# Attention on one core: squares moved to ScalarE, and a new order of transfers, splits, exponentials, sums and small operations in a step

**Trace summary.** The page is one execution under the profiler, slowest core; times in us unless marked ns, Lnnn a source line. Parts: engine busy times, 40 slices in busy tenths (PEclk is TensorE's granted clock), DMA queues, the critical chain, the costliest instruction groups (busy, mean ns, idle before and its releaser), DMA issues. The chain is left out here.

```text
span 3846.5 us, 82732 instructions
## 1 busy us (share of the span) xinstructions
PE 3316.2 (86%) x22408; PEld 3143.2 (82%) x22408; DVE 2471.2 (64%) x6787; ACT 1880.4 (49%) x3584; POOL 1997.2 (52%) x1719
## 2 busy tenths in 40 slices
PE   7689999999999999999999999999999985875264
PEld 5489999989999999999999999999999984764254
DVE  7567777777777777777777777777777763554122
ACT  5445555555555555555555555555555552221132
POOL 1465555555555555555555555555555532264686
PEclk9899999999999999999999999999999997887687
DMA  3312222222222222222222222222222217230488
GB/s 122 133 65 71 70 71 78 71 76 80 70 70 70 73 76 71 75 70 70 70 72 77 71 70 70 70 70 70 75 76 70 70 50 172 64 68 12 109 197 198
DMA packets 299195, 315.43 MB, mean 82 GB/s; under 512 B 132976, under 2 KB 250608, under 8 KB 298736
## 3 DMA queue, kind: packets, MB, share of 16 engines
q1 hardware_dynamic: 282608, 296.64, 26.0%
q0 software_dynamic: 16384, 16.89, 2.5%
HBM read 261.43 MB, written 52.04 MB: 81 GB/s over the span
## 5 line engine op out<-in xcount | busy, mean ns | idle before, releaser
L672 POOL TENSOR_TENSOR attn_k_sq<-attn_kT_raw 128x416 f32<-128x416 f32 (+1 forms) x512 | 484.6, 947 | 782.7 <-ACT attn_kT_raw L742 605.3
L1006 PE MATMUL attn_o_ps<-attn_pT,attn_v_hi 128*128 128x256 f32 (+1 forms) x3328 | 653.7, 288 | 92.9 <-DVE attn_oT L852 91.4
L769 ACT ACTIVATE attn_pT<-attn_pT 128x512 fp32r<-128x512 f32 (+1 forms) x896 | 504.6, 563 | 441.3 <-PE attn_pT L989 435.0
L1006 PEld LDWEIGHTS attn_o_ps<-attn_pT,attn_v_hi 128*128 128x128 f32 (+1 forms) x3328 | 560.8, 191 | 117.0 <-DVE attn_pT L882 87.0
L867 DVE CUSTOM_DVE_ANT_0 attn_probs<-attn_s,attn_krb 128x416 f32<-128x416 f32 (+1 forms) x1024 | 576.7, 563 | 88.3 <-PE attn_s L975 83.9
L731 ACT ACTIVATE attn_probs<-attn_probs,attn_shift,attn_rqb 128x801 f32<-128x801 f32 (+1 forms) x512 | 540.3, 1055 | 146.1 <-DVE attn_shift L908 138.4
L882 DVE TENSOR_TENSOR attn_pT<-attn_pT 128x512 fp32r<-128x512 f32 (+1 forms) x896 | 570.1, 636 | 58.7 <-ACT attn_pT L769 50.2
L686 POOL TENSOR_TENSOR attn_k_r<-attn_k_ms,attn_neg_half 128x13 f32<-128x13 f32 x128 | 310.9, 2429 | 563.8 <-DVE attn_k_ms L815 563.8
L753 ACT ACTIVATE attn_v_hi<-attn_v 128x512 fp32r<-128x512 f32 (+1 forms) x448 | 253.8, 567 | 601.8 <-PE attn_v L953 593.1
L831 DVE TENSOR_TENSOR attn_v_lo<-attn_v,attn_v_hi 128x512 fp32r<-128x512 f32 (+1 forms) x448 | 291.0, 650 | 377.0 <-ACT attn_v_hi L753 375.5
L989 PE MATMUL attn_pT<-attn_ident,attn_probs 128*128 128x128 f32 (+1 forms) x3328 | 514.6, 274 | 0.0
(11 more groups left out here) (199 smaller groups left out, 6569.1 us busy)
## 6 DMA issues: line engine op xcount, KB each, us to landing
attn_krb<-scratch_krow SPq DMA_DIRECT2D x256, 416.0 KB, 5.0
attn_c_raw<-ctxT SPq DMA_DIRECT2D x32, 1602.0 KB, 7.1
scratch_qT<-query_qw SPq DMA_DIRECT2D x16, 1024.0 KB, 4.4
attn_q_raw<-scratch_qT SPq DMA_DIRECT2D x32, 512.0 KB, 3.3
attn_rden_b<-scratch_rden SPq DMA_DIRECT2D x128, 128.0 KB, 4.6
scratch_oT<-attn_oT SPq DMA_DIRECT2D x128, 128.0 KB, 1.7
rec_oT<-scratch_oT SPq DMA_DIRECT2D x32, 512.0 KB, 7.0
scratch_krow<-attn_k_rT SPq DMA_DIRECT2D x512, 1.6 KB
```

The source lines that it names most:

```text
L672: pool.tensor_tensor(k_sq[:, g % 2, 0:z - a], kT_raw[:, g % 2, 0:z - a], kT_raw[:, g % 2, 0:z - a], ALU.mult).then_inc(k_squared, 1)
L769: act.activation(pT[:rows, bank, 0:n, 0], pT_ps[bank][:rows, 0:n], ACT.Copy).then_inc(pT_hi_ready, 1)
L1006: last = pe.matmul(o_ps[:], v[:n, hh // 2, t, head], pT[:n, bank, i, low], start=t == 0 and n3 == 0, stop=t == NT - 1 and n3 == 2)
```

**Timings so far.**

- median of three runs: 3860.17 us
- the profiled execution, its time and its span: 3848.29 us, 3846.5 us
- TensorE matmul busy: 3316.2 us (86%)
- VectorE busy: 2471.2 us (64%)
- ScalarE busy: 1880.4 us (49%)
- GpSimd busy: 1997.2 us (52%)
- mean granted TensorE clock: 0.944
- TensorE busy from 2000 to 2500 us: 468.21 of 500 us

**Reference program.**

```python
q = (hidden_states @ Wq).reshape(B, S, N_HEADS, HEAD_DIM)
k = (encoder_hidden_states @ Wk).reshape(B, S_enc, N_KV_HEADS, HEAD_DIM)
v = (encoder_hidden_states @ Wv).reshape(B, S_enc, N_KV_HEADS, HEAD_DIM)
q = rms_norm(q, q_norm_w)
k = rms_norm(k, k_norm_w)
k = jnp.repeat(k, groups, axis=2)
v = jnp.repeat(v, groups, axis=2)
scores = jnp.einsum('bqhd,bkhd->bhqk', q, k) * scale
probs = jax.nn.softmax(scores, axis=-1)
out = jnp.einsum('bhqk,bkhd->bqhd', probs, v)
out = out.reshape(B, S, N_HEADS * HEAD_DIM)
return out @ Wo
```

**Patch.** The squares of a key chunk are made by ScalarE from the PSUM bank, where GpSimd made them from the SBUF copy; the next projection waits for both readings. Key chunk 1 moves from slot 3 to 2; the sums of all four chunks are made in the step that projects them. The last of four exponentials moves into the next step's slot 0, and the denominators to slot 1. In slot 0 TensorE projects values ahead of the product with the values. The context is loaded from ScalarE's queue and split over two heads; the inverse denominators' transfers come ahead of the norms'. Every engine's loop has the hint for its back edge. The diff, without blank lines:

```diff
@@ -385,14 +385,19 @@
     SCORES = {0: [(0, 0), (1, 0)], 1: [(0, 1), (1, 1)], 2: [(0, 2), (0, 3)], 3: [(1, 2), (1, 3)]}
     COMPLETE = {2: 0, 3: 1}
     HALVES = bounds(KEYS, KEYS // 2 + 1)
-    EXPS = {3: (0, 0), 4: (1, 0), 5: (0, 1), 6: (1, 1)}
-    NE = len(EXPS)
+    EXPS = {3: (0, 0), 4: (1, 0), 6: (0, 1)}
+    LATE_EXP = (1, 1)
+    NE = len(EXPS) + 1
     ORDER = [c for s in sorted(SCORES) for c in SCORES[s]]
-    KEY_AT = {1: 0, 3: 1, 4: 2, 5: 3}
+    KEY_AT = {1: 0, 2: 1, 4: 2, 5: 3}
     VALUE_AT = [{0: 0, 2: 1, 4: 2, 6: 3}, {0: 4, 2: 5, 4: 6}]
-    SUM_AT = {3: 0, 5: 1, 6: 2}
+    SUM_AT = {3: 0, 4: 1, 5: 2, 6: 3}
+    SPLIT_AT = {(1, 2): 0, (1, 6): 1, (2, 0): 2, (2, 1): 3}
     SLOTS_OF = [1 + max(i for i, s in enumerate(SLOTS) if TILES[s[0]][0] < z) for _, z in CHUNKS]
@@ -515,7 +520,7 @@
             step(0, 0, True, False, True, True)
             for h in range(1, KH):
                 step(0, h, True, True, True, True)
-            with eng.Fori(1, B - 1) as b:
+            with nc.Fori(1, B - 1, engines=[eng.engine], hint_back_edge=True) as b:
                 for h in range(KH):
                     step(b, h, True, True, True, True)
             for h in range(KH):
@@ -529,7 +534,7 @@
         def next_context(b, h):
-            return h == 1 and not (isinstance(b, int) and b == B - 1)
+            return not (isinstance(b, int) and b in (-1, B - 1))
         def turned(b, h, j):
@@ -563,21 +568,12 @@
                 sp.dma_start(w_raw[n], w.rearrange("(c p) e -> p c e", p=P)).then_inc(w_loaded, 16)
             sp.dma_start(rq[:], d["rq"]).then_inc(w_loaded, 16)
-            def load_context(b):
-                wait_from(sp, c_hi_ready, b * NC)
-                wait_from(sp, c_lo_ready, b * NC)
-                waits_here(sp, passed)
-                sp.dma_start(c_raw[:], d["ctxT"][bass.ds(b, 1)].rearrange("a c p k -> (a p) c k")
-                             ).then_inc(c_loaded, 16)
             def load_queries(b):
                 wait_from(sp, q_lo_ready, b * KH)
                 waits_here(sp, passed)
                 sp.dma_start(q_raw[:].rearrange("p h r -> p (h r)"),
                              d["qT"][bass.ds(b, 1)].rearrange("a p h s -> (a p) (h s)")).then_inc(q_loaded, 16)
-            load_context(0)
             load_queries(0)
             def before_this(b, h):
@@ -585,11 +581,6 @@
                 return (h - 1) % KH, b if h > 0 else b - 1
             def step(b, h, scores, values, project, norm):
-                if scores and not (isinstance(b, int) and b == B - 1):
-                    if h == 0:
-                        load_context(b + 1)
-                    if h == 1:
-                        load_queries(b + 1)
                 hh, bb = before_this(b, h)
                 if values:
@@ -598,6 +589,13 @@
                     with nc.allow_non_contiguous_dma("256 numbers, a column each of two"):
                         sp.dma_start(d["rden"][bass.ds(bb * KH + hh, 1)].rearrange("u q p -> p (u q)"),
                                      rden[:, hh % 2]).then_inc(rden_stored, 16)
+                    sp.wait_ge(rden_stored, at(b, h, -1, 16, 16))
+                    waits_here(sp, passed)
+                    wait_from(sp, o_ready, at(b, h, -1, 1, -1))
+                    waits_here(sp, passed)
+                    sp.dma_start(rden_b[:, hh % 2], d["rden"][bass.ds(bb * KH + hh, 1)].rearrange(
+                        "u q p -> u (q p)").broadcast_to([P, ROWS])).then_inc(rden_b_ready[hh % 2], 16)
                 if norm:
                     sp.wait_ge(k_r_turned, at(b, h, 1, 1, 1))
@@ -605,15 +603,6 @@
                     for r in range(Q32):
                         sp.dma_start(d["krow"][bass.ds(b * KH + (h + 1), 1), :, r, :].rearrange("u t e -> (u t) e"),
                                      k_rT[r * 32:r * 32 + NT]).then_inc(k_r_stored, 16)
-                if values:
-                    sp.wait_ge(rden_stored, at(b, h, -1, 16, 16))
-                    waits_here(sp, passed)
-                    wait_from(sp, o_ready, at(b, h, -1, 1, -1))
-                    waits_here(sp, passed)
-                    sp.dma_start(rden_b[:, hh % 2], d["rden"][bass.ds(bb * KH + hh, 1)].rearrange(
-                        "u q p -> u (q p)").broadcast_to([P, ROWS])).then_inc(rden_b_ready[hh % 2], 16)
-                if norm:
                     sp.wait_ge(k_r_stored, at(b, h, 1, 16 * Q32, 16 * Q32))
                     waits_here(sp, passed)
                     row = d["krow"][bass.ds(b * KH + (h + 1), 1)].rearrange("u t r e -> u (t r e)")
@@ -630,6 +619,8 @@
                     waits_here(sp, passed)
                     sp.dma_start(d["oT"][bass.ds(bb, 1), :, hh * QPK:(hh + 1) * QPK, :].rearrange(
                         "a p h s -> (a p) (h s)"), oT[:, hh % 2]).then_inc(o_stored[hh % 2], 16)
+                if scores and h == 0 and not (isinstance(b, int) and b == B - 1):
+                    load_queries(b + 1)
             pipeline(sp, step)
             for stored in o_stored:
@@ -662,15 +653,6 @@
                 pool.wait_ge(q_hi_ready, at(b, h, 0, 1, 1))
                 pool.tensor_tensor(q_lo[:, h], q_raw[:, h], q_hi[:, h], ALU.subtract).then_inc(q_lo_ready, 1)
-            def squares(b, h, g):
-                a, z = CHUNKS[g]
-                pool.wait_ge(kT_raw_ready, at(b, h, 2, NC, g + 1))
-                wait_from(pool, k_summed, at(b, h, 2, NC, g - 1))
-                pool.tensor_tensor(k_sq[:, g % 2, 0:z - a], kT_raw[:, g % 2, 0:z - a], kT_raw[:, g % 2, 0:z - a],
-                                   ALU.mult).then_inc(k_squared, 1)
             def split_keys(b, h, g):
@@ -695,27 +677,35 @@
                     if norm and j == 1:
                         inverse_norms(b, h)
                     if project and j in KEY_AT:
-                        squares(b, h, KEY_AT[j])
                         split_keys(b, h, KEY_AT[j])
-                    if project and j in KEY_AT and next_context(b, h):
-                        split_context(b + 1, KEY_AT[j])
+                    if (h, j) in SPLIT_AT and next_context(b, h):
+                        split_context(b + 1, SPLIT_AT[h, j])
                 queries_after(b, h, scores, split_queries)
             pipeline(pool, step)
         @block.scalar
         def _(act):
+            def load_context(b):
+                wait_from(act, c_hi_ready, b * NC)
+                wait_from(act, c_lo_ready, b * NC)
+                waits_here(act, passed)
+                act.dma_start(c_raw[:], d["ctxT"][bass.ds(b, 1)].rearrange("a c p k -> (a p) c k")
+                              ).then_inc(c_loaded, 16)
+            load_context(0)
             act.wait_ge(w_loaded, 48)
             for raw, hi in zip(w_raw, (wk_hi, wv_hi)):
                 act.activation(hi[:], raw, ACT.Copy).then_inc(w_hi_ready, 1)
-            def split_context(b, h, g):
+            def split_context(b, g):
                 a, z = CHUNKS[g]
                 act.wait_ge(c_loaded, b * 16 + 16)
-                if h == 1:
-                    act.wait_ge(kT_ready, at(b - 1, h, 2, NC, g + 1))
+                if not (isinstance(b, int) and b == 0):
+                    act.wait_ge(kT_ready, at(b - 1, 1, 2, NC, g + 1))
                     act.wait_ge(v_ready, pair_at(b - 1, 1, SLOTS_OF[g]))
                 act.activation(c_hi[:, :, a:z], c_raw[:, :, a:z], ACT.Copy).then_inc(c_hi_ready, 1)
@@ -725,21 +715,24 @@
                 wait_from(act, s_ready, at(b, h, -KH + 1, NSC, 0))
                 act.activation(q_hi[:, h], q_raw[:, h], ACT.Copy).then_inc(q_hi_ready, 1)
-            def exponentials(b, h, q, half):
+            def exponentials(b, h, off, q, half):
                 a, z = HALVES[half]
-                act.wait_ge(shift_ready, at(b, h, 0, QT, q + 1))
-                act.activation(probs[:, h % 2, q, a:z], probs[:, h % 2, q, a:z], ACT.Exp, bias=shift[:, q:q + 1],
-                               scale=rqb[:, h * QT + q:h * QT + q + 1],
-                               accum_out=den_parts[:, h % 2, q, half:half + 1]).then_inc(exp_ready, 1)
+                hh = (h + off) % KH
+                act.wait_ge(shift_ready, at(b, h, off, QT, q + 1))
+                act.activation(probs[:, hh % 2, q, a:z], probs[:, hh % 2, q, a:z], ACT.Exp, bias=shift[:, q:q + 1],
+                               scale=rqb[:, hh * QT + q:hh * QT + q + 1],
+                               accum_out=den_parts[:, hh % 2, q, half:half + 1]).then_inc(exp_ready, 1)
             def keys(b, h, g):
                 a, z = CHUNKS[g]
                 act.wait_ge(kT_ready, at(b, h, 2, NC, g + 1))
-                wait_from(act, k_squared, at(b, h, 2, NC, g - 1))
                 wait_from(act, kT_lo_ready, at(b, h, 2, NC, g - 1))
                 act.activation(kT_raw[:, g % 2, 0:z - a], kT_ps[:, 0:z - a], ACT.Copy).then_inc(kT_raw_ready, 1)
+                wait_from(act, k_summed, at(b, h, 2, NC, g - 1))
```

(50 more changed lines are left out.)

**Effect.** The kernel now needs 9.0% more time.

The changed kernel takes 4202.93 us (median of 4 runs, 4185.76 to 4222.23), the kernel before 3858.06 us, timed beside it: a ratio of 1.0899, 95% interval 1.0844 to 1.0954. It is 9% slower, where 3% faster was forecast. The profiled execution has a span of 4220.5 us.

A forecast was written before the change was run, and what follows sets the result against it. TensorE was taken to bound the attention stage, its two waits holding all the gain: 178 x 0.75 = 133 us saved, 3860 - 133 = 3727, said as 3730 us, 8 times in 10 between 3680 and 3800.

The forecast's parts named there:

- TensorE's two waits: Attention stage, 400 to 3000 us: the only waits of any size, 78.0 + 77.6 = 155.6 us, scaled to 178 us over the stage.
- a quarter of that in short new waits: Attention stage: a quarter of the 178 us was taken to come back on TensorE, leaving 133 us saved.
- The fold's wait: TensorE waiting for VectorE's last sum of squared keys, 77.6 us; should go almost whole with sums made a step earlier.
- The second reading of the key bank: ScalarE squaring keys from PSUM: estimated at the copy's 0.5 us each, about 256 us more on a half idle engine.
- The output bank's wait: Product with the values waiting for the drain, 1.4 us on average; a 1.56 us projection block covers the mean, not the longest.
- the range that was given for the whole change: Time of the whole changed kernel: between 3680 and 3800 us, 8 times in 10.
- The rival to slower that was named: Fuller, in-order ScalarE holds the key bank every chunk, TensorE pays all 256 us: 3938 us; slower at all given 0.05.

**Why the prediction was wrong.**

**The main cause.** The change reorders one in-order queue. SyncE stores the inverse denominators as 256 single numbers, and the transfer that needs them back can go only when the store is confirmed, 8.7 to 10.2 us later in three steps of the changed kernel. Before, the stores of the key norms were issued inside that time. After, they stand behind it: in the step read, norms ready at 1495.16 us leave at 1501.87, where before they left 0.4 us after they were ready. SyncE's listed waits for this store rose from 21.9 to 788.8 us between 400 and 3000 us. The norms' broadcast then lands after the next head's first score, and TensorE waits 2.6 us in each step (255.5 us over 100 steps). With this order undone the changed kernel took 3892.49 us in place of 4202.93 (1.0061 of the kernel before in place of 1.0899); with the order kept and the store shortened, from 256 pieces of 4 bytes to 128 of 8, it took 3627.92 us.

**The second part.** The last exponential and the denominators were moved one slot later, so the same slow store starts later: in the steps read it was issued 5.7 us before the norms were ready in the kernel before, and 4.1 us in the changed one. With the order undone, taking this back too brought 3892.49 down to 3750.34 us (1.0061 to 0.9718). The same order put alone into the kernel before, with its earlier denominators, cost 3.05% (3990.18 us), much less than in the changed kernel. That the order and the late denominators lie on one chain and add up there fits these runs; it is not shown, since the late denominators were never put in alone.

**The clock adds to the price.** Behind one such wait, of 2.72 us, TensorE's granted clock was 0.50 for 6 us, and matmuls started 0.35 us apart in place of 0.19; behind another, of 1.36 us, it stayed 1.00. From 400 to 3000 us the granted clock fell from 0.98 to 0.94. A step grew from 23.2 to 26.0 us: 1.5 us of that were idle time and 1.3 us longer matmuls, some 1.1 of them by the clock (an estimate from the granted clocks).

**The step that failed.** The prediction took TensorE's two waits, for the output bank and for the fold of the squared keys, 155.6 us (178 us over the stage), as all that could move, and put the price as a quarter of that in short new waits, from ScalarE alone. It put the change's moves on SyncE's queue, and the later denominators behind them, at nothing, without a reason; they brought a new wait of 255.5 us. A list of TensorE's waits shows only what has no slack today; the 9.6 us between the store and the load behind it stood in the trace of before (1497.62 to 1507.26), harmless only because the norms' stores were issued inside it. The change took that slack away.

**What was right, and what only looked so.** The fold's wait went as said, from 77.6 to 3.9 us. The second reading of the key bank took the estimated 0.5 us. The output bank's wait was to be covered by a block of value projections of 1.56 us; it fell from 78.0 to 21.6 us, but with the order on SyncE's queue undone it was 89.9 us: VectorE, which drains the bank, waited 262.8 us for the later denominators there. With these back in their earlier place too, VectorE waited 13.3 us, and neither old wait is listed for TensorE: only then does the block cover it. That run, without the two parts that hold the norms back, took 3750.34 us, inside the range that was given for the whole change and 20 us from its centre of 3730. With the short store, and the whole change kept, the gain is larger than was thought possible: 0.9376 of the kernel before, over 6%, where all of the 178 us would be 4.6%. There TensorE was busy 499 of 500 us at a granted clock of 1.00, where it was busy 468.21 at 0.98 before. The forecast bounded the gain by the waits alone, and left out what the clock gives back when the last of them goes.

**The rival to slower that was named** was ScalarE holding the key bank on every chunk, for 3938 us. It did not happen: from 400 to 3000 us TensorE's list in the changed kernel has no wait for that bank, and with the squares back on GpSimd the changed kernel took 4288.64 us (1.1083), more and not less. That the time was slower, as this rival said, is no support for it.

**What stays open.** The run with both parts undone (0.9718) and the changed kernel with the short store (0.9376) lie 0.034 apart, some 130 us. TensorE's wait in the scores, 71.3 us from 400 to 3000 us in the slower of the two, is some 79 us over the 128 steps (the window holds 116) and would account for more than half; the rest was not taken apart. The other parts of the change, as the hint for the back edge and the context load on ScalarE's queue, were not tried one by one; the run of 3627.92 us has them all, so together they do not cost the time.

**What to carry to other kernels.**

When a change reorders an in-order queue of transfers, read that queue's timeline before and ask of each wait what was issued while it ran: a wait moved ahead of independent transfers delays them by what is left of it (6.7 us in the step read here), though no compute engine waited for it before. For a chain that goes through memory and back, write down its length and the time at which it must land, and treat a step with slack as one that can lose it. A store of many tiny pieces that something waits for is worth reshaping into fewer and longer ones first: here that brought 4202.93 down to 3627.92 us. In the kernel before, where the store was off the path, the same reshaping gained next to nothing (0.9964).

**What the runs showed of the hardware.**

The store of the inverse denominators is 1 KB. Halving the number of its pieces, at twice the size, more than halved the time from its issue to the load that waits for it. Transfers in a window around one store, with 256 pieces, in the changed kernel (1541 to 1551 us):

```profile
DMA  0000032000000000000000000000000000000000
...
DMA packets 272, 0.00 MB, mean 0 GB/s; under 512 B 272, under 2 KB 272, under 8 KB 272
```

and with 128 pieces (1507 to 1511 us):

```profile
DMA packets 144, 0.00 MB, mean 0 GB/s; under 512 B 144, under 2 KB 144, under 8 KB 144
```

The packets fall by the 128 pieces. The first strip has 40 slices of 0.25 us, so its packets are recorded 1.25 to 1.75 us into the window, from 1542.25 to 1542.75 us, but the load behind the store goes only at 1550.47. From 1543 to 1550 us no packet is recorded at all, so most of the time lies after the recorded packets. The store issued at 1541.47 thus took 9.0 us, against 3.7 and 3.1 us in the two steps read with pairs. What passes in that time no run here shows, nor whether the number or the size of the pieces matters. The Trainium skill ("DMA: Bandwidth & Descriptors", Anatomy of one DMA) puts the fixed cost near 2 us, for another issuing path, and most of it in the confirmation from the target memory. That the wait lies behind the data agrees with these rows; the size does not, for the store of single numbers.
